# A recommender tower in fp32: the dense group of each step moved two banks later, the last sums divided anew between VectorE and GpSimd, and the first product of step 0 in two instructions

**Profile.** One profiled execution on the slowest core, in us unless ns is written; L12 is line 12 of the kernel. 1 busy time (PEld: TensorE's weight loads), 2 busy tenths in 40 slices (PEclk: granted clock), 3 DMA queues, 4 the chain that ended last, 5 costly groups with the idle time before them and its releaser, 6 DMA issues.

```text
span 260.8 us, 3740 instructions; the slowest of 8 cores (257.6 to 260.8 us)
## 1 busy us (share of the span) xinstructions
PE 241.7 (93%) x1064; PEld 186.0 (71%) x1064; DVE 215.7 (83%) x453; ACT 180.9 (69%) x619; POOL 215.9 (83%) x141
## 2 busy tenths in 40 slices
PE   7827999999999999989998999899989998999986
PEld 3716676867688588848884888488848884888884
DVE  6425584999999999969996999699978998799922
ACT  2703285966799489938994899479947995699602
POOL 6786192995689969997999799979997999999950
PEclk9975999999999999999999999999999999999999
DMA  6994029946000494039502500160000000000000
GB/s 172 278 326 146 1 81 297 270 162 209 0 1 0 116 280 172 0 83 254 226 5 54 187 3 0 39 202 1 4 0 0 0 3 3 0 0 1 3 0 0
DMA packets 9062, 23.33 MB, mean 89 GB/s; under 512 B 1473, under 2 KB 1730, under 8 KB 8658
## 3 DMA queue, kind: packets, MB, share of 16 engines
q1 hardware_dynamic: 8624, 22.89, 28.7%
q0 software_dynamic: 416, 0.21, 0.4%
q10 hardware_dynamic: 2, 0.00, 0.0%
HBM read 22.29 MB, written 0.80 MB: 89 GB/s over the span
## 4 chain that ended last, share of the span: by engine, by line
POOL 38%; PE 24%; DVE 15%; issue 15%; DMA 4%; ACT 2%; POOLq 1%; SPq 0%; DVEq 0%
POOL paired_sum L472 17%; PE ps_a L1069 7%; POOL z L449 6%; PE ps_d L1069 6%; DVE parts L748 5%; POOL folded_sum L487 4%; DMA looked<-in_small_tables 4%; POOL parts L487 4%; DVE y L760 4%; POOL parts L496 4%; PE ps L1011 3%; PE ps_d L1104 2%; ACT pools L583 2%; POOL z L457 1%; PE ps L1036 1%
## 5 line engine op out<-in xcount | busy, mean ns | idle before, releaser
L583 ACT ACTIVATE pools<-ps_a,rows 128x128 f32<-128x128 f32 x564 | 154.5, 392 | 20.2 <-PE ps_a L1069 18.7
L472 POOL TENSOR_TENSOR paired_sum<-pools 128x1024 f32<-128x1024 f32 x31 | 74.6, 2407 | 17.8 <-ACT pools L583 17.7
L748 DVE SCALAR_TENSOR_TENSOR parts<-ps_d,rows,parts 128x128 f32<-128x128 f32 x304 | 82.9, 343 | 3.3 <-PE ps_d L1069 0.9
L760 DVE TENSOR_REDUCE y<-parts 128x128 f32<-128x1024 f32 x31 | 61.9, 1997 | 4.4 <-POOL parts L496 4.4
L1069 PE MATMUL ps_a<-wh,yh 128*128 128x512 f32 x141 | 54.9, 389 | 0.0
L1069 PE MATMUL ps_a<-wl,yh 128*128 128x512 f32 x141 | 52.4, 390 | 0.4 <-ACT yh L637 0.4
L1069 PE MATMUL ps_a<-wh,yl 128*128 128x512 f32 x141 | 52.5, 391 | 0.0
L1069 PE MATMUL ps_d<-wh,yl 128*128 128x512 f32 x107 | 42.0, 393 | 0.6 <-DVE parts L748 0.6
L1069 PE MATMUL ps_d<-wl,yh 128*128 128x512 f32 x107 | 41.7, 390 | 0.0
L1069 PE MATMUL ps_d<-wh,yh 128*128 128x512 f32 x107 | 41.7, 389 | 0.0
L1011 PE MATMUL ps<-z,w_both 128*128 128x512 f32 x56 | 26.8, 603 | 5.2 <-POOL z L449 5.2
(11 more groups left out here) (123 smaller groups left out, 252.7 us busy)
## 6 DMA issues: line engine op xcount, KB each, us to landing
xs<-x_dram SPq DMA_DIRECT2D x35, 256.0 KB, 4.8
w_plain<-in_filter SPq DMA_DIRECT2D x1, 2048.0 KB, 12.7
looked<-x_last SPq DMA_DIRECT2D x1, 2048.0 KB, 14.4
xp<-x_dram SPq DMA_DIRECT2D x7, 256.0 KB, 3.4
parts<-in_filter SPq DMA_DIRECT2D x1, 1024.0 KB
parts<-in_filter SPq DMA_DIRECT2D x2, 512.0 KB, 18.4
w<-in_w_top SPq DMA_DIRECT2D x2, 512.0 KB, 6.0
looked<-in_small_tables SPq DMA_DIRECT2D x1, 960.0 KB
```

What stands on the lines that cost most here:

```text
L472: nc.gpsimd.tensor_tensor(paired_sum[:, :, :], pools[:, e % 2, 0:n, :], pools[:, e % 2, n:2 * n, :], ALU.add).then_inc(paired, 1)
L583: ins = nc.scalar.activation(pools[:, e % 2, HB * a + i, :], ps_a[number % A_RING][:, i * N:(i + 1) * N], ACT.Copy, scale=rows[:, x:x + 1])
L748: ins = nc.vector.scalar_tensor_tensor(out=parts[:, e, i, :], in0=bank[:, i * N:(i + 1) * N], scalar=rows[:, x:x + 1], in1=parts[:, e, i, ...
L760: nc.vector.tensor_reduce(y1[:, e, :], parts[:, e, 0:PART_UNITS, :].rearrange("p u n -> p n u"), AX.X, ALU.add).then_inc(reduced, 1)
```

**Old kernel.**

| what | value |
|---|---|
| time, median of 3 runs | 263.27 us (263.26 to 263.46) |
| the profiled execution's own time | 262.66 us |
| its span, slowest core (all cores) | 260.8 us (257.6 to 260.8) |
| busy: TensorE, VectorE, ScalarE, GpSimd | 93%, 83%, 69%, 83% |
| one bank of three passes, L1069 | 0.68 us |
| GpSimd: pair L472, fold L487, merge L496 | 2.41, 1.31, 1.35 us each |
| GpSimd: z of one unit L449 | 2.57 us mean |
| VectorE: reduce L760 | 2.00 us mean |
| VectorE: all of a bank's four additions L748 | 1.11 us |
| ScalarE: high part of y0, L632 | 0.60 us |
| GpSimd: L512, then L516 and L518, in the last step | 1.28, then 0.73 and 0.45 us |

**Reference program.**

```python
# e: 1024 x 32 fields x 32, gathered from 32 tables by ids
x0 = prev = e
for W in (filter_0, filter_1):                    # each to 128 channels
    z = einsum('bhd,bmd->bhmd', x0, prev)         # h: 32 fields, m: 32, then 128
    cur = relu(einsum('bpd,pn->bnd', z.reshape(b, h * m, d), W[0]))
    prev = cur                                    # y0 after filter_0, y1 after filter_1
    outs.append(cur)
z = concatenate(outs, axis=1).sum(-1)             # sums over d of y0 and of y1
h = relu(concatenate([z, dense_ctx]) @ W_top1 + b_top1)
h = relu(h @ W_top2 + b_top2)
y = h @ W_top3
```

**Patch.** The group of steps 1 to 6 stands behind bank 2 of part 3 instead of bank 0, and the high and low parts of y0 stand behind banks 3 and 4 instead of 1 and 2. `acc1` and `y1_plus` become two halves of one tile; GpSimd no longer adds the last `y1_plus` nor sums `acc1` over; VectorE does both in one reduction ahead of its last `reduce_h`. ScalarE's last rectified parts go to a tile of their own. GpSimd sums `acc0` over behind its last `merge` instead of behind that of part 0. VectorE's `full_product(0)` is two instructions of two slices each, and the transposes wait for their own half.

```diff
-MM_AT = (3, 0)
+MM_AT = (3, 2)
...
-Y0_AT, HIGH_Y0_AT = (3, 2), (3, 1)
+Y0_AT, HIGH_Y0_AT = (3, 4), (3, 3)
...
-        y1_plus = sb("y1_plus", [P, DC, N])
+        sums1 = sb("sums1", [P, 2 * DC, N])
+        acc1, y1_plus = sums1[:, 0:DC, :], sums1[:, DC:, :]
+        y1_last = sb("y1_last", [P, DC - 1, N])
         acc0 = sb("acc0", [P, COLS])
-        acc1 = sb("acc1", [P, DC, N])
...
-        FULL_MADE = (1, 3, 4, 5)
-        HALF_MADE = (2, 6)
+        FULL_MADE = (2, 4, 5, 6)
+        HALF_MADE = (3, 7)
...
-                    if (q, e) == (QS - 1, 0):
-                        pool.wait_ge(acc0_made, QS)
-                        sum_over(acc0[:, :], sum0, 1, sum0_made)
-                    if (q, e) == (QS - 1, 1):
-                        add_1(QS - 2)
-                        pool.wait_ge(acc1_made, QS - 2)
-                        sum_over(acc1[:, :, :].rearrange("p e n -> p (e n)"), sum1, 2, sum1_made)
+
+            pool.wait_ge(acc0_made, QS)
+            sum_over(acc0[:, :], sum0, 1, sum0_made)
...
-                nc.scalar.activation(y1_plus[:, r, :], y1[:, r, :], ACT.Relu).then_inc(y1_last_rectified, 1)
+                nc.scalar.activation(y1_last[:, r, :], y1[:, r, :], ACT.Relu).then_inc(y1_last_rectified, 1)
...
-            act.wait_ge(acc1_made, QS - 2)
             rectify_last(0)
...
-            def full_product(e):
+            def full_product(e, first=0, last=U0 - 2):
...
-            full_product(0)
+            full_product(0, 0, 1)
+            full_product(0, 2, 3)
             half_product()
...
+            dve.wait_ge(y1_rectified, QS - 1)
+            dve.wait_ge(acc1_made, QS - 3)
+            nc.vector.tensor_reduce(sum1[:, :], sums1[:, :, :].rearrange("p u n -> p n u"), AX.X,
+                                    ALU.add).then_inc(sum1_made, 1)
             reduce_h(QS - 1, DC - 2)
...
-                pe.wait_ge(z0_made, HALF_MADE[0] if j == U0 - 1 else FULL_MADE[0])
+                pe.wait_ge(z0_made, j // 2 + 1)
...
-                ins = nc.tensor.matmul(ps_rest[:, 0:P], y1_plus[:, r, :], ident[:, :], start=False, stop=r == DC - 2)
+                ins = nc.tensor.matmul(ps_rest[:, 0:P], y1_last[:, r, :], ident[:, :], start=False, stop=r == DC - 2)
```

More of the change, by code:

```diff
@@ L761, in reduce_h @@
                                         AX.X, ALU.add).then_inc(reduced, 1)
-            def full_product(e):
-                plain, shifted = first_factors(e, 0, U0 - 2)
-                nc.vector.tensor_tensor(zb[:, e, 0:U0 - 1, :].rearrange("p j (h s) -> p j h s", s=SHIFTS), plain, shifted,
-                                        ALU.mult).then_inc(z0_made, 1)
+            def full_product(e, first=0, last=U0 - 2):
+                plain, shifted = first_factors(e, first, last)
+                nc.vector.tensor_tensor(zb[:, e, first:last + 1, :].rearrange("p j (h s) -> p j h s", s=SHIFTS), plain,
+                                        shifted, ALU.mult).then_inc(z0_made, 1)
             def half_product():
```

**Forecast.** TensorE alone was to bound, at 25.5 us a step; 5.3 for six steps, 1.0 at the end and 0.2 from the halved product sum to 6.5, thin margins perhaps keeping 0.1: 256.9 us, range 255.2 to 259.8.

**Outcome.** Faster: a run takes 2.6% less time than it did.

| | before | after |
|---|---|---|
| time, median of 5 runs | 263.26 us (262.30 to 263.46) | 256.57 us (255.22 to 256.68) |
| the profiled execution's own time | 262.66 us | 255.22 us |
| its span, slowest core (all cores) | 260.8 us (257.6 to 260.8) | 253.3 us (248.7 to 253.3) |
| busy: TensorE, VectorE, ScalarE, GpSimd | 93%, 83%, 69%, 83% | 94%, 85%, 71%, 84% |

The ratio is 0.9739, with a 95% interval from 0.971 to 0.9769: about 6.7 us faster. It is taken over fast runs alone and leaves out one of the five after, 256.64 us, which counts as slow, so it is not quite the ratio of the two medians above.

What follows compares the result with a forecast made beforehand.

Steps and rivals of the forecast that it cites:

- The loop: Steps 2 to 6: GpSimd's z to its next z takes 26.7 us; two banks fewer behind the group take out 1.36.
- The floor: Steps after the change: GpSimd needs about 25.4 us, TensorE 25.5 for 32 banks and an unbroken group, so TensorE alone bounds.
- The low part of y0: Behind the group, five banks leave 3.4 us; filling, additions and low part take 2.75, so it fits with 0.65 spare.
- Its way to a slower kernel: VectorE delivers y0's low part 2.5 us late, TensorE stands 1.8 us before six steps: about 267.7 us; chance of slower 0.03.
- how much VectorE would hold back: VectorE nearly full up to 113 us: steps 1 and 2 give 0.9 together, steps 3 to 6 1.1 each, 5.3 in all.
- The end: Behind the 32 matmuls: TensorE's run ends the chain instead of VectorE's last reduction, about 1.0 us sooner.
- The relief itself: At the end: GpSimd sheds 3.2 us ahead of its last pair; VectorE's new reduction takes about 2 us.
- the halved product: Start of step 0: VectorE's first product in two halves lets TensorE's transposes start about 0.2 us earlier.

**Why the prediction was right, and which of its steps missed.**

**The cause of the gain.** In the kernel before, TensorE stood still inside the dense group of each step because GpSimd's z came 1.2 us late, and z was late because of a loop: z, the rest of the group, six banks, ScalarE's take, about 19 us of GpSimd's own work, z. Moving the group behind two more banks took 1.36 us out of that loop. The step fell from 26.7 to 25.46 us, at which TensorE has no idle time left; over the five stretches between the groups of steps 1 to 6 that is 5.46 of the 6.7 us. The loop is shown from two sides. Moved by one bank only, the step took 26.0 us. With the group left in its old place and GpSimd relieved of its merges (the fifth bank of parts 0 and 2 is then missing from the sum), z came in time and the step was 25.46 us all the same. So the gain is that of the loop, and not of what VectorE or ScalarE do during the group.

**The floor.** The prediction put TensorE's own step at 25.5 us and GpSimd's at about 25.4, so that TensorE would bound by little. TensorE has 25.46. Of GpSimd's idle time ahead of its pair 0.13 of 1.36 us is left, so a round of its own takes 25.33 (24.86 of it busy, the rest hand-overs of 0.08 us between its own instructions). Its z came 0.27 us ahead of need in step 2, and 0.22 to 0.28 in steps 2 to 6 on all cores: right, and as narrow as said. TensorE's figure can be checked by what a pass costs. A bank of three fp32r passes takes 0.68 us, 227 ns a pass; the Trainium skill, "TensorE: Matmul & The Clock Gate", section "Back-to-back issue gap", gives about 216 ns for 512 columns at the full clock as the gap of an isolated matmul, and the trace is 5% above it. For a stream of weight loads and matmuls the same section gives about 131 ns; the passes here, each with a weight load of its own, are such a stream and take 227, so for them the measurement decides. Each fp32 matmul of the group shows as two rows 0.43 us apart, 0.86 us in all; "FP8 and Floating Point Precision", section "TensorE Precision Notes", in the same skill, says that true fp32 takes four passes, and 0.86 over 0.227 is 3.8, which is near it.

**The low part of y0.** With the low part of y0 two banks nearer to the bank that reads it, the prediction saw 2.75 us of work for 3.4 us of banks in steps 1 to 6, and 0.65 us to spare. In step 2 the margin was 0.81 us (done at 117.30, read at 118.11). Its way to a slower kernel, a late low part in each of six steps, didn't come about.

**Missed: step 0.** The constant that moves the low part of y0 also holds in step 0, whose group stays in its old place. There VectorE is behind, and the additional bank ahead of the low part made TensorE wait 0.85 us ahead of step 1. From the group of step 0 to that of step 1 it cost 0.26 us; with the old places of y0's parts for step 0 alone it took 30.07 us on core 5, where the changed kernel has 30.33 on that core. The prediction had looked at this path for the six other steps only.

**Missed: how much VectorE would hold back.** The prediction docked steps 1 and 2 because VectorE was nearly full up to 113 us (26.19 of 26.50 us), and counted 5.3 us for all six steps. In the stretch from the group of step 1 to that of step 2 TensorE was unbroken too, 25.46 us. What VectorE did take back stood elsewhere: the 0.26 us just named, and in step 7, where TensorE, now ahead, waited 0.67 us for VectorE's product with `far_z` before the 32 matmuls. VectorE's timeline shows no pause from 217.42 us, behind the group of step 6, to the end of this product at 236.96, so it and not TensorE sets that stretch. Where only the group's place was changed, the wait is the same, 0.65 to 0.68 us on all cores. From the last group to these matmuls the gain was 0.65 us instead of 1.2; where z was early and the group in its old place, VectorE had no pause behind that group, and the same stretch was 1.2 us shorter than before (25.05 against 26.25). By that difference the later place costs about 0.55 us there. All in all six steps gave 5.46 + 0.65 - 0.26 = 5.85 us, 0.55 more than predicted.

**The end.** The prediction took 1.0 us for it, as GpSimd would no longer end the chain and TensorE's run behind the 32 matmuls would. Measured: 0.94 (17.18 to 16.24 us), with the group moved or not. The relief itself was mis-sized: the prediction had GpSimd shed 3.2 us ahead of its last pair, while the rows of the work that GpSimd loses or puts off, 1.28 us once and 0.73 and 0.45 us twice each, add up to 3.64. From the pair of step 6's last part to GpSimd's last pair it takes 17.89 us before and 14.07 after, 3.82 less. The forecast didn't depend on it, as the term was taken from TensorE's run, and TensorE did end the chain. But it treated the two parts as a plain sum, and they lean on each other. With the group moved and the last sums left to GpSimd, TensorE came 1.2 us a step sooner, but GpSimd, with its additions of the last step, couldn't follow all the way: the last reduction waited 5.10 us for it instead of 4.42, and the end took 17.83 us. Beside a moved group the new division is worth 1.6 us, alone 0.9. By time: with the group alone moved 257.79 us, with the sums alone divided anew 262.11, with neither 262.74 in these runs; the whole change took 256.57 us, beside 263.26.

**Missed: the halved product.** VectorE's first product of step 0 was made in two instructions, so that TensorE's transposes could start sooner; the prediction gave it 0.2 us. It brought the first bank 0.25 us closer (3.86 to 3.61), and all of it was gone by the group of step 0: from the first product to that group 25.73 us after, 25.65 before, 25.65 on core 6 where only the group's place was changed, 25.63 to 25.71 on cores 4 to 7 where only the sums were, 25.69 to 25.70 on these cores with the split product and the group one bank later. What takes it back is VectorE. Its next product took 1.32 us instead of 1.04, the two behind it 2.98 together instead of 2.69, and TensorE's transposes behind the third bank waited 0.43 us for them. The timelines, the kernel before and the one after:

```profile
32.26 1.04 DVE L766 TENSOR_TENSOR xs<-rows 128x512 f32<-128x512 f32 x1
34.33 2.69 DVE L766 TENSOR_TENSOR xs<-rows 128x512 f32<-128x512 f32 x2
37.07 0.55 PE L998 MATMUL ps_d<-ident,xs 128*128 128x128 f32 x3
```

```profile
31.29 1.32 DVE L762 TENSOR_TENSOR xs<-rows 128x512 f32<-128x512 f32 x1
33.32 2.98 DVE L762 TENSOR_TENSOR xs<-rows 128x512 f32<-128x512 f32 x2
36.36 0.55 PE L999 MATMUL ps_d<-ident,xs 128*128 128x128 f32 x3 [0.43 <-DVE xs L762]
```

From the first product to these transposes it takes 6.79 us before and 6.84 after. Why the products behind the split one take longer stays open.

Together: 5.85 for the steps, 0.94 for the end and -0.08 for the start (0.25 gained up to the first bank, 0.33 lost behind it) make 6.71 us by the trace; 6.5 was predicted before 0.1 was docked. That the sum is so near is in part luck: 0.55 too little for the steps and 0.28 too much for the halved product offset each other.

**What to carry to other kernels.**

A wait that repeats once a step often belongs to a loop through several engines: add up one round of it from the rows and compare it with each engine's own work per step; the gain of an edit ends where the next longest of them begins, here after 1.24 of 1.36 us. When a place in a schedule is moved, look at the first and the last step by themselves, as their neighbours stand elsewhere. Relieving the engine that ends the chain is worth more once the rest of the kernel is faster, here 1.6 us instead of 0.9.

**What the runs showed of the hardware that was not expected.**

With the group moved and the last sums left to GpSimd, TensorE idled 1.31 to 1.37 us ahead of the last product with the identity, where before it had idled 0.67. On four of eight cores (0, 1, 3, 4) the granted clock then fell, on core 4 already in the first layer (8 matmuls in 2.08 us instead of 1.16), on the others by the second: its 16 matmuls took 3.41 us on core 1, 2.00 on core 7, and the way from the 32 matmuls to the end was 19.31 to 19.45 us instead of 17.82 to 17.83. The idle time alone doesn't decide it, for cores 2 and 6, whose clock stayed, had the longest, 1.37 us; what does stays open. The windows of core 1 about it give the busy time of TensorE, its weight loads, VectorE, ScalarE and GpSimd (x instructions), and then the granted clock. A mean of 0.53 in a stretch is the lower of the two levels, 1.2 GHz instead of 2.4, for almost all of it.

```profile
242.70:246.60 3.90, 2.59 (x24) 2.40 (x22) 1.89 (x1) 0.59 (x2) 1.43 (x2) 1.00 0.00 0
249.00:251.90 2.90, 2.90 (x16) 2.90 (x15) 0.30 (x1) 0.00 (x0) 0.00 (x0) 0.53 0.00 0
```

The timeline of core 1 there:

```profile
246.60 0.49 PE L1174 MATMUL ps_d<-ident,y_plus 128*128 128x128 f32 x2 [1.31 <-ACT y_plus L618]
247.54 1.37 PE L1180 MATMUL ps_a<-sum_t,w 128*128 128x128 f32 x8 [0.45 <-DVE sum_t L969]
248.71 3.41 PE L1188 MATMUL ps_d<-h,w 128*128 128x128 f32 x16
```

The Trainium skill, "TensorE: Matmul & The Clock Gate", section "What's actually happening", names these two levels and an activity monitor that sets them; the 0.53 agrees, being close to half. The slowest core of that execution, core 7, was not among the four, so the fall didn't make its span. No core of the changed kernel shows it (16.18 to 16.25 us to the end on all eight).
